# Node features kept in rows from the end of the first network to the output, and a message stage with its indices resident

**Profiler page.** How to read it: one execution, slowest core, us unless ns; L and a number is a source line. 1 busy time by engine, 2 the same in 40 slices (tenths; PEclk the granted TensorE clock), 3 DMA queues, 4 the chain that set the end, 5 groups by cost and what they waited for, 6 DMA issues and landing times. The chain is left out here.

```text
span 4153.6 us, 44069 instructions
## 1 busy us (share of the span) xinstructions
PE 2693.0 (65%) x11307; PEld 1685.0 (41%) x11307; DVE 1955.9 (47%) x4213; ACT 972.5 (23%) x2423; POOL 2133.6 (51%) x1941
## 2 busy tenths in 40 slices
PE   0135886566663468836766633489859999649694
PEld 0113553555552245525555521144425555324342
DVE  4113665556654435525655553100149999530205
ACT  0002332122224233312222342150113333200001
POOL 3026887777774078877777542460037777500000
PEclk9995555778785655557878755599869999779796
DMA  9957999888983489968889721167326666337370
GB/s 376 351 147 255 367 368 303 238 265 263 263 245 73 122 301 375 375 180 241 263 263 268 228 58 45 47 176 282 114 75 170 170 170 171 94 135 269 136 269 16
DMA packets 747183, 885.45 MB, mean 213 GB/s; under 512 B 169037, under 2 KB 639125, under 8 KB 706305
## 3 DMA queue, kind: packets, MB, share of 16 engines
q1 hardware_dynamic: 390898, 539.93, 38.4%
q0 software_dynamic: 118784, 157.05, 16.2%
q10 hardware_dynamic: 237344, 186.68, 13.8%
HBM read 454.00 MB, written 429.48 MB: 213 GB/s over the span
## 5 line engine op out<-in xcount | busy, mean ns | idle before, releaser
L1531 POOL DMA_INDIRECT att_rows<-table,kvrow x784 | 797.7, 1018 | 252.2 <-issue 232.8
L1252 POOL DMA_INDIRECT matrix<-count,place x392 | 612.0, 1561 | 154.8 <-issue 117.0
L1555 PE MATMUL att_pq<-att_query,att_mate 128*128 128x128 f32 x1568 | 293.6, 347 | 400.7 <-DVE att_prod L1712 315.9
L1424 PE MATMUL tab_bank<-wk,tab_kv 32*128 32x256 f32 x1600 | 407.7, 694 | 101.4 <-DVE tab_part L1354 95.8
L2008 POOL DMA_INDIRECT msg_rows<-rows,msg_idx x392 | 380.6, 971 | 125.0 <-issue 115.5
L1555 PEld LDWEIGHTS att_pq<-att_query,att_mate 128*128 128x128 f32 x1568 | 264.1, 252 | 441.8 <-issue 353.1
L1354 DVE COPY tab_part<-tab_bank 128x512 f32<-128x512 f32 x400 | 266.2, 687 | 315.7 <-DMA table<-tab_part 210.2
L1586 PE MATMUL att_po<-att_message,att_mate 128*128 128x264 f32 (+1 forms) x1568 | 389.9, 403 | 10.0 <-ACT att_out L1654 5.2
L1424 PE MATMUL tab_bank<-wv,tab_kv 32*128 32x256 f32 x1600 | 361.4, 622 | 0.0
L1712 DVE TENSOR_TENSOR att_prod<-att_rows,att_pq 128x512 f32<-128x512 f32 x196 | 134.6, 687 | 424.6 <-DMA att_rows<-table,kvrow 424.0
L1586 PEld LDWEIGHTS att_po<-att_message,att_mate 128*128 128x128 f32 x1568 | 302.9, 236 | 62.5 <-DVE att_message L1763 23.5
(11 more groups left out here) (356 smaller groups left out, 4050.8 us busy)
## 6 DMA issues: line engine op xcount, KB each, us to landing
table<-tab_part SPq DMA_DIRECT2D x200, 1024.0 KB
gsum_cells<-matrix SPq DMA_DIRECT2D x50, 1604.0 KB
att_sums<-att_out ACTq DMA_DIRECT2D x196, 272.0 KB
att_query<-query_rows SPq DMA_DIRECT2D x196, 256.0 KB
matrix<-a ACTq DMA_DIRECT2D x25, 1604.0 KB
nb_cells<-matrix SPq DMA_DIRECT2D x25, 1604.0 KB
query_rows<-a ACTq DMA_DIRECT2D x16, 1568.0 KB
tab_keys<-cells SPq DMA_DIRECT2D x98, 256.0 KB
```

The lines of the kernel that those rows point to most:

```text
L1252: nc.gpsimd.indirect_dma_start(D.matrix, bass.IndirectOffsetOnAxis(ap=K.place[:, col:col + 1], axis=0), K.count[:, col:col + 1], None, com ...
L1424: last = nc.tensor.matmul(bank[q % 2 * 4 + quad][:, k * (W // 2):(k + 1) * (W // 2)], kv[u][rows, k, :], w[rows, q * 8:q * 8 + 8, :].rearr ...
L1531: nc.gpsimd.indirect_dma_start(rows[g % RR][:, j, :], None, D.table, bass.IndirectOffsetOnAxis(ap=K.kvrow[:, t:t + 1], axis=0)).then_inc(r ...
L1555: last = nc.tensor.matmul(pq[g % 2][:, j * P:(j + 1) * P], mate[g % RS][:, j, :], query[g % RQ][:, j, :], start=True, stop=True)
```

**Timings so far.**

| what | value |
|---|---|
| time, median of 3 | 4153.81 us (4149.95 to 4159.36) |
| the profiled execution's own time | 4155.62 us |
| its span in the trace | 4153.6 us |
| granted TensorE clock, mean | 0.762 of full speed |
| TensorE / weight loads busy | 2693.0 us (65%) / 1685.0 us (41%) |
| VectorE / GpSimd / ScalarE busy | 1955.9 (47%) / 2133.6 (51%) / 972.5 us (23%) |
| indirect gathers of the attention (L1531) | 784, 797.7 us busy, 252.2 us idle before them |
| indirect gathers of the messages (L2008) | 392, 380.6 us busy, 125.0 us idle before them |

**Computes.**

```python
h = x                                                   # (3125, 128)
# 0: two layers of typed, edge-typed attention, then
y0 = gt(x) @ ff_w + ff_b
# 1: aggregation with edge attributes
edge_agg = segment_sum(edge_attr @ We + be, dst)
x_comb = concatenate([x, edge_agg], -1)
y1 = relu((x_comb + segment_sum(x_comb[src], dst)) @ W1 + b1) @ W2 + b2
# 2: messages: radial network of 8 numbers an edge, times 4 geometric numbers,
#    times the source node through W_up; segment_sum over dst; W_out
# 3: two graph convolutions, each followed by batch norm (relu after the first)
h = x @ W; agg = segment_sum(h[src] * edge_norm[:, None], dst); y3 = batch_norm(agg + b)
# between and behind them: x = layernorm(x + y)
```

**Modification.** From the end of the first network on, the features `x` lie as rows (node on the partition). Four stages take the place of some twenty: `first_rows` and three calls of `next_rows`. Each works on four tiles at a time: the addition, a layernorm by `bn_stats` and `bn_aggr` on VectorE and one activation a tile on ScalarE, then a transpose and the weights of the next network. `We` is multiplied into the lower half of `W1` once, the last batch norm's gain is a diagonal matrix that the last stage multiplies by, and the output is stored from `x`. The radial stage now comes ahead of `first_rows`, and the message weights are made inside the first neighbour sum. In the message stage the indices and edge numbers are loaded once; rings of 8 take the place of rings of 4; the loop is unrolled; one of the two scalings goes from VectorE (one instruction) to ScalarE (four, one a tile); the two radial matmuls of a group read different halves of the partitions. The attention's rings go from 4 to 8 queries, from 4 to 6 messages and from 3 to 4 outputs.

```diff
@@ build @@
-            rows, last = sb("h_rows", [P, NT, P], st=inner), sb("h_last", [P, NP], st=inner)
-            collect(nc, K, "hcol", D.h_slots, P, rows, [last])
-            linear(nc, K, "ff", a, [(D.L0_gnn_ff_w, last)], D.L0_gnn_ff_b)
-        load_input(nc, K, D)
-        layernorm(nc, K, "norm0", K.x, K.x, add=a)
-        ends(nc, K, D, "eae", a)
-        linear(nc, K, "emb", b, [(D.L1_gnn_We, a)], row_term=(D.L1_gnn_be, D.degree))
         radial(nc, K, D, "rad", range(42, TURNS))
-            rows_linear(nc, K, "w1", rows, [(D.L1_gnn_W1[0:P, :], K.x), (D.L1_gnn_W1[P:2 * P, :], b)])
-            adjacency(nc, K, D, "nb", rows, c, a, relu_bias=D.L1_gnn_b1)
-        linear(nc, K, "w2", a, [(D.L1_gnn_W2, c)], D.L1_gnn_b2)
-        layernorm(nc, K, "norm1", K.x, K.x, add=a)
+                first_rows(nc, K, D, "open", x, rows)
+                adjacency(nc, K, D, "nb", rows, c, a, relu_bias=D.L1_gnn_b1, prepare=(up, *down))
-            message_weights(nc, K, D, up, down)
-            linear(nc, K, "upl", a, [(up, K.x)])
-            to_rows(nc, K, "ur", a, dram=D.rows)
+            next_rows(nc, K, D, "mid", x, cols=c, weight=D.L1_gnn_W2, bias=D.L1_gnn_b2, through=up, dram=D.rows)
             messages(nc, K, D, "msg", down)
-        ends(nc, K, D, "mse", a)
-        layernorm(nc, K, "norm2", K.x, K.x, add=a)
-        degree_scale(nc, K, D)
+        K.isd, diagonal = sb("isd", [P, NP]), sb("diagonal", [P, P])
         for l in range(2):
-                rows_linear(nc, K, f"gcn{l}", rows, [(w, source)], scale=K.isd_rows)
+                if l == 0:
+                    next_rows(nc, K, D, "late", x, through=w, rows=rows, scale=K.isd_rows)
+                else:
+                    rows_linear(nc, K, "gcn", rows, [(w, c)], scale=K.isd_rows)
                 adjacency(nc, K, D, f"gsum{l}", rows, a, b)
-            batch_norm(nc, K, D, f"bn{l}", a, bias, gain, shift, c, relu=l == 0)
-        layernorm(nc, K, "norm3", K.x, K.x, add=c)
-        store_nodes(nc, K, out)
+            batch_norm(nc, K, D, f"bn{l}", a, bias, gain, shift, c, diagonal if l else None)
+        next_rows(nc, K, D, "last", x, cols=c, weight=diagonal, bias=shift, final=out)
@@ first_rows, new: TensorE, for each k of seven (four tiles, the last one) @@
+            def settle(k):
+                pe.wait_ge(hidden_in[k], 16 * m)
+                for j in range(m):
+                    last = nc.tensor.transpose(h_flip[:, j * P:(j + 1) * P], h_rows[:, k * J + j, :], K.ident[:, :])
+                last.then_inc(h_turned, 1)
+                pe.wait_ge(h_copied, k + 1)
+                for j in range(m):
+                    nc.tensor.matmul(acc[u][:, j * P:(j + 1) * P], K.all_ones[0:1, :], ff_bias[:, :], start=True, stop=False)
+                    last = nc.tensor.matmul(acc[u][:, j * P:(j + 1) * P], h_turn[u][:, j * P:(j + 1) * P], ff[:, :],
+                                            start=False, stop=True)
+                last.then_inc(mapped, 1)
+                pe.wait_ge(held, k + 1)
+                for j in range(m):
+                    last = nc.tensor.transpose(e_flip[:, j * P:(j + 1) * P], scaled[u][:, j, :], K.ident[:, :])
+                last.then_inc(e_turned, 1)
+            def join(k):
+                pe.wait_ge(normed, k + 1)
+                for j in range(m):
+                    last = nc.tensor.transpose(x_flip[:, j * P:(j + 1) * P], x[:, k * J + j, :], K.ident[:, :])
+                last.then_inc(x_turned, 1)
+                pe.wait_ge(e_copied, k + 1)
+                pe.wait_ge(x_copied, k + 1)
+                for j in range(m):
+                    nc.tensor.matmul(res[u][:, at], degree[:, t * P:(t + 1) * P], w_degree[:, :], start=True, stop=False)
+                    nc.tensor.matmul(res[u][:, at], e_turn[u][:, at], w_edge[:, :], start=False, stop=False)
+                    last = nc.tensor.matmul(res[u][:, at], x_turn[u][:, at], w_top[:, :], start=False, stop=True)
+                last.then_inc(joined, 1)
+            for k in range(n + 1):
+                if k < n:
+                    settle(k)
+                if k >= 1:
+                    join(k - 1)
@@ first_rows, new: GpSimd @@
+            for k in range(n):
+                for t in range(tiles(k).start, tiles(k).stop):
+                    nc.gpsimd.indirect_dma_start(h_rows[:, t, :], None, D.h_slots, ...)
+                for t in range(tiles(k).start, tiles(k).stop):
+                    nc.gpsimd.indirect_dma_start(e_rows[:, t, :], None, D.sums, ...)
@@ next_rows, new: VectorE, for each k (first_rows has the same from total on) @@
+                nc.vector.tensor_tensor(total[u][:, 0:m, :], more, x[:, tiles(k), :], ALU.add).then_inc(added, 1)
+                for j in range(m):
+                    last = nc.vector.bn_stats(stat[u][:, j, :], total[u][:, j, :])
+                for j in range(m):
+                    last = nc.vector.bn_aggr(mv[u][:, j, :], stat[u][:, j, :])
+                dve.wait_ge(rooted, k + 1)
+                nc.vector.reciprocal(rs[u][:, 0:m], sd[u][:, 0:m]).then_inc(over, 1)
+                nc.vector.scalar_tensor_tensor(nm[u][:, 0:m], mv[u][:, 0:m, 0:1].rearrange("p j o -> p (j o)"), -1.0, rs[u][:, 0:m],
+                                               ALU.mult, ALU.mult).then_inc(over, 1)
+                if k >= 1 and through is not None:
+                    keep(k - 1)
@@ next_rows, new: ScalarE @@
+            for k in range(n + 1):
+                if k >= 1 and through is not None:
+                    copy_x(k - 1)
+                if k < n:
+                    act.wait_ge(summed, k + 1)
+                    nc.scalar.activation(sd[u][:, 0:m], mv[u][:, 0:m, 1:2].rearrange("p j o -> p (j o)"), ACT.Sqrt,
+                                         bias=K.eps[:, 0:1]).then_inc(rooted, 1)
+                    act.wait_ge(over, 2 * k + 2)
+                    for j in range(m):
+                        last = nc.scalar.activation(x[:, k * J + j, :], total[u][:, j, :], ACT.Identity,
+                                                    scale=rs[u][:, j:j + 1], bias=nm[u][:, j:j + 1])
+                    last.then_inc(normed, 1)
@@ attention @@
-    RR, RS, RQ, RM, LAG = 12, 12, 4, 4, 6
+    RR, RS, RQ, RM, RO, LAG = 12, 12, 8, 6, 4, 6
@@ messages @@
-            groups(pool, step)
+            for g in range(G):
+                if g >= RR:
+                    pool.wait_ge(dimmed, g - RR + 1)
+                    pool.wait_ge(scaled, g - RR + 1)
+                for j in range(J):
+                    t = g * J + j
+                    nc.gpsimd.indirect_dma_start(rows[g % RR][:, j, :], None, D.rows,
+                                                 bass.IndirectOffsetOnAxis(ap=src[:, t:t + 1], axis=0)).then_inc(rows_in[g % RR], 16)
+            def weigh(g):
+                pe.wait_ge(hidden_in[g % RS], 32 * (g // RS + 1))
+                for n in range(2):
+                    half = slice(n * 64, n * 64 + 64)
+                    nc.tensor.matmul(pr[n][:, :], a3[half, :], hidden[g % RS][half, :], start=True, stop=True).then_inc(radial, 1)
+            def dim(g):
+                act.wait_ge(rows_in[g % RR], 16 * J * (g // RR + 1))
+                if g >= 2:
+                    act.wait_ge(turned, 2 * (g - 2) + 1)
+                for j in range(J):
+                    last = nc.scalar.activation(sc[g % 2][0][:, j, :], rows[g % RR][:, j, :], ACT.Copy, scale=edge[:, g, j, 0:1])
+                last.then_inc(dimmed, 1)
-                nc.vector.tensor_tensor(sc[u][0][:, :, :], rows[k][:, :, :],
-                                        edge[k][:, :, 0:1].broadcast_to([P, J, P]), ALU.mult).then_inc(scaled, 1)
@@ batch_norm @@
+            if diagonal is not None:
+                link(nc.vector.tensor_scalar(diagonal[:, :], K.ident[:, :], st[:, 4:5], None, ALU.mult))
+                return
             link(nc.vector.tensor_scalar(y[:, :], y[:, :], st[:, 4:5], cols[:, 2:3], ALU.mult, ALU.add))
```

More of the change, by code:

```diff
@@ L359, in wipe_matrix @@
         act.dma_start(cells[i], K.zero[:, 0:AW]).then_inc(K.wiped, 16)
[L362 to L398, removed]
@@ L401, in ends @@
[L401 to L448, removed]
@@ L451, in linear @@
[L451 to L508, removed]
@@ L1093, in adjacency @@
         ext = s.ps("ext")
+        zeroed, weights_in, made = s.sem("zeroed"), s.sem("weights_in"), s.sem("made")
+        up, *down = prepare or (None,)
+        tmp = [s.sb(f"tmp{i}", [P, 32]) for i in range(2)]
+        out_scale = 1.0 / (10.0 * (2 * 32) ** 0.5)
         matrix = D.matrix[0:NP * AW, :].rearrange("(t p c) o -> t p (c o)", p=P, c=AW)
@@ L1111, in _ @@
             nc.gpsimd.iota(ids[:, :], pattern=[[1, NP]], base=0, channel_multiplier=0).then_inc(numbered, 1)
+            if prepare is not None:
+                for m in (up, *down, *tmp):
+                    nc.gpsimd.memset(m[:, :], 0.0).then_inc(zeroed, 1)
         @block.tensor
@@ L1469, in attention @@
```

(152 more changed lines are left out.)

639 lines of the change are left out of this document (392 added, 247 removed).

**Estimate beforehand.** Node stages run alone, with no engine short; gathers pace messages and attention. Opening 79, middle 45, late 60, end with batch norm 16, messages 12, attention 8: 220, from 4154 to 3934 us, range 3895 to 3975.

**Outcome.** Run time went down by 2.2%.

The changed kernel takes 4066.09 us (median of 8 runs, 4060.83 to 4073.29) where the kernel before takes 4159.19 beside it: the ratio is 0.9781, with a 95% interval of 0.9770 to 0.9792, so it is 2.2% or 93 us faster. The forecast was 3934, range 3895 to 3975.

A forecast was written before the change was run, and what follows sets the result against it.

The forecast's parts named there:

- the opening's chain of steps for four tiles: Opening: transpose, copy, map, sum, statistics, root, activations, copy, join; about 16 us, seven times, 108 where 187 stood, removing 79.
- the middle at 48: Between neighbour sum and messages: one stage of some 48 us replaces 93 us, removing 45.
- the end at 38: Last layernorm and the turning and storing of the rows: 50 us in all become 38.
- the gathers fill the stage: Message stage: GpSimd's 392 gathers, 380.6 us busy and 125.0 idle, only 9.4 of it waiting for indices, fill it.
- minus 12: Message stage: 12 us less; moving one scaling to ScalarE frees VectorE but not the stage.
- The late stage: Behind the messages, up to the first GCN weights: about 110 us become 50, with 25 gathers; minus 60.
- the batch norms: Second batch norm loses two passes of 1.9 us; with the end's saving, minus 16.
- The attention's deeper rings: Attention, said to be paced by gathers too: deeper rings give 8 us.
- The strongest way to the other side: Unrolled message loop: ScalarE's activations hold up in-order turns, period 5.1 to 7.5 us, 98 times, kernel 4170; slower given 0.04.

**Why the prediction was wrong, and what set the time.**

The direction and the stages were right, the size was not: 93 us in place of 220.

The main cause of the gain is that the node stages run together in four: the opening (hidden rows and edge sums to the rows of the neighbour sum), the middle (from that sum to the messages), the late one (from the messages to the first graph convolution) and the end. They take 326 us (159+67+54+46) where the old ones took 440 (190+89+108+53). That is 114 us, read from the two traces and not split further by a run; the message stage, rewritten beside it, gave 23 of them back. Two things kept most of the rest of the forecast 220 us away: the one-row matmuls of the new stages, and gathers that VectorE holds up in the message stage.

**The new node stages were mis-sized, above all the opening.** The prediction estimated the opening's chain of steps for four tiles at about 16 us, 108 in all, the middle at 48 and the end at 38. That estimate is the step that failed: it has no term for the one-row matmuls, none for the clock and none for the start and the end of a stage. Between the first and the seventh turn of hidden rows lie 118 us, 20.9 a pass from the third on; 24 us go by before the first and 17 behind the seventh, and the opening takes 159. The middle and the end take 64 and 46. Each bias, and the degree term, is a matmul of one row (the trace shows each float32 matmul as a pair of passes), a hundred in the three stages. Made of 128 rows that are zero but for the first, the same sums leave them 82 us shorter, a pass of the opening takes 13.7 us, and the kernel takes 3985.80 us, ratio 0.9559 where the change had 0.9781. So the expected gain of these stages was there, and the one-row matmuls took most of it back: with the full form the opening takes 117 us, the middle 40 and the end 29, where 108, 48 and 38 were predicted. That the opening comes near 108 is in part luck, since the shorter pass makes up for a start and an end that were not in the estimate.

**The clock.** In the changed kernel it was 0.50 in all of the opening, the middle and the end, although TensorE was busy for 104 of 158, 55 of 64 and 36 of 46 us. With full matmuls it was busy for less (57 of 117, 25 of 40, 14 of 29 us) and the clock was higher: 0.69, 0.88 and 0.74. Where the opening adds up its three matmuls a tile, TensorE was busy nearly without a break in both kernels (4.00 of 4.00 us and 6.83 of 7.00); behind full pairs the clock rose to 1.0, behind pairs with one-row pairs among them it stayed at 0.50. The prediction did not look at it. Part of the 82 us is the clock's, as the pairs at 0.22 us show; how much was not separated.

**The messages: "the gathers fill the stage" was right, "minus 12" was not.** The gathers follow each other almost without a break, and the stage follows them: from its first instruction to its last store it takes 516 us when they take 496, 528 at 504, 546 at 524 and 558 at 538, over the changed kernel and three of its variants. The prediction took 12 us off; that was more than there was to win, as only 9.4 us of the gathers' idle time was waits for indices. And the prediction took the length of a gather as given, and the relief of VectorE and TensorE as harmless: that is the step that failed here. A gather that starts while VectorE's scan (the running sum, 1.27 us) is under way is held until the scan has ended. Timeline of the changed kernel, GpSimd's gathers and VectorE:

```profile
3355.42 0.94 POOL L2099 DMA_INDIRECT msg_rows<-rows,msg_src  x1 [0.30 <-issue]
3355.94 0.68 DVE L2207 TENSOR_TENSOR msg_prod<-msg_pr,msg_un 128x512 f32<-128x512 f32 x1
...
3356.53 1.28 DVE L2232 TENSOR_TENSOR_SCAN msg_run<-same_sb,msg_run,msg_total 128x512 f32<-128x512 uint8 x1
3356.66 1.90 POOL L2099 DMA_INDIRECT msg_rows<-rows,msg_src  x1 [0.30 <-issue]
...
3357.89 0.69 DVE L2198 TENSOR_TENSOR msg_sc<-msg_rows,msg_edge 128x512 f32<-128x512 f32 x1
...
3358.86 0.94 POOL L2099 DMA_INDIRECT msg_rows<-rows,msg_src  x1 [0.30 <-issue]
```

The gather at 3356.66 starts 0.13 us after the scan and lasts 1.90 us; it ends 0.75 us behind the scan's end, while the scaling (3357.89 to 3358.58) already runs. Its neighbours last 0.94. In the kernel before, the place of the gathers in VectorE's round of work was fixed:

```profile
3302.72 0.96 POOL L2008 DMA_INDIRECT msg_rows<-rows,msg_idx  x1 [0.31 <-issue]
3302.96 1.27 DVE L2139 TENSOR_TENSOR_SCAN msg_run<-same_sb,msg_run,msg_total 128x512 f32<-128x512 f32 x1
3303.98 1.01 POOL L2008 DMA_INDIRECT msg_rows<-rows,msg_idx  x1 [0.30 <-issue]
3304.15 0.66 DVE L2103 TENSOR_TENSOR msg_sc<-msg_rows,msg_edge 128x512 f32<-128x512 f32 x1
```

One gather began 0.24 us ahead of the scan and lasted 0.96, the next 1.02 us behind its start, near its end, and lasted 1.01; so it was in 91 of 98 groups, by the starts in the timeline. In the changed kernel the place wandered: 65 gathers began 0.05 to 0.95 us behind a scan's start (before the change, 2), and nearly all of these were held, up to 1.93 us; the gathers near a scan's end, and some at the start of a scaling, were held for less. What these 65 took over 0.94 us comes to 30.4 us, of 36.0 for all 392; in the kernel before it was 11.7 for all. The difference of the last two is the 24 us that the gathers lost. With the scan's input put in PSUM, 70 gathers began there and took 0.95 us at most: the kernel took 4039.20 us, ratio 0.9699, and the stage 516 us. The Trainium skill, page "SBUF — State Buffer", section "SBUF: two separate sides", says that a VectorE operation with two SBUF inputs and a GpSimd operation that reads SBUF exclude each other for the whole instruction, whichever starts first. For the gathers the traces agree: scan and scaling have two such inputs, and the operations with one input in PSUM held nothing up. For the other direction they do not, and here the measurement decides. A scan that begins while a gather has run for 0.2 us or more takes 1.27 us as always. Only a gather that starts just behind a scan's start lengthened the scan, by 0.06 us at most:

```profile
3224.25 1.32 DVE L2232 TENSOR_TENSOR_SCAN msg_run<-same_sb,msg_run,msg_total 128x512 f32<-128x512 uint8 x1
3224.32 0.94 POOL L2099 DMA_INDIRECT msg_rows<-rows,msg_src  x1 [0.30 <-issue]
```

Five scans of the changed kernel are like this one (1.29 to 1.32 us, the gather 0.03 to 0.07 us behind their start and not held). With both scalings on VectorE there were 47 (1.31 to 1.33 us), beside 17 gathers that began 0.06 to 0.11 us behind a scan's start and were held for all of it (1.92 to 1.97 us). So a gather holds VectorE up for a short part of its 0.94 us at most, and not for the whole of it.

What let the place wander is TensorE's shorter work. The two radial matmuls on different halves of the partitions run together (0.28 us a pass by the busy time, 111.5 us for 392, where it was 196.1), and TensorE is busy for 438 of 547 us in place of 505 of 529. With both on one half and all transfers kept, it is busy for 506 of 527, the place is fixed again (83 gathers just ahead of the scan, 83 near its end), the gathers take 504 us, so that 20 of the lost 24 us are back, and the kernel takes 4054.49, ratio 0.9728. Putting the second scaling back on VectorE did not fix it (4078.18 us, ratio 0.9792): moving that scaling to ScalarE is not the cause by itself, and VectorE's being full is not the condition. Why TensorE's pace fixes the place and VectorE's does not was not settled.

**The rest.** The late stage (54 us) and the batch norms came as predicted. The attention's deeper rings gave nothing that can be seen: from 264 us to its last update the kernel takes 2247 us before and 2254 after, with the 784 gathers at 797.7 and 800.5 us busy and the same 252.2 idle. The prediction had said that the attention is paced by its gathers, and still counted 8 us for deeper rings, though 232.8 of the 252.2 us idle before these gathers was issue time; the two do not go together. The strongest way to the other side, ScalarE's activations holding up the turns so that the message loop's period goes from 5.1 to 7.5 us, did not come: the stage takes 546 us for 98 groups, 5.6 each, ScalarE was busy for 268 of the 547 us, and with the scaling back on VectorE the stage was no shorter (558 us).

**What to carry to other kernels.**

When a stage is merged so that TensorE is on its chain, cost each matmul by its form: a one-row bias matmul of 128 columns cost more than a full one and slowed the one behind it, and the clock stayed low with it; filling the operand with zeros to 128 rows made three stages 82 us shorter here. When GpSimd's indirect gathers pace a stage, look at what VectorE reads: put one of the two inputs of a long operation in PSUM, or the gathers wait for it whenever they fall behind its start. And an engine relieved beside a bottleneck may cost time: a place in the order of two engines' work that happened to fit is lost.

**What the runs showed of the hardware.**

- Matmul pairs of 128x128 float32 at the granted clock of 0.50 follow each other at 0.43 us when both have 128 rows; a one-row pair takes 0.72 us there, and the full pair behind it 0.59 to 0.72. Full pairs at the granted clock of 1.0 follow at 0.22 us.
- The clock was lower with TensorE busier: 0.50 at 66% busy with one-row matmuls, 0.69 at 49% with full ones in the same stage. It stayed at 0.50 over a stretch of 7.00 us in which TensorE was busy for 6.83 with one-row pairs among full ones, and rose from 0.50 to 1.0 in a row of full pairs without a break.
- An indirect gather of 128 rows (128 float32 numbers each) takes 0.94 us alone, and up to 1.93 when it starts just behind the start of a 1.28 us scan with two SBUF inputs; with one of them in PSUM it took 0.94 or 0.95 at the same place. One that starts ahead of the scan is not held; one that starts up to 0.08 us behind its start is in many cases not held either, and the scan then takes 1.29 to 1.34 us in place of 1.27.
- Two matmuls on different halves of the partitions took 111.5 us of TensorE for 392 passes, on the same half 196.1.
